# Low halves of projections taken from PSUM, and one pair of probabilities in eight on VectorE

## The diff under test

ACT no longer writes the float32 copy for the pieces o, qk and v, only the high part (for x it still does). DVE takes the low part of o and v as PSUM minus high part, and of qk as (PSUM plus bias) minus high part in one instruction. The PSUM buffer of such a piece is therefore given back to PE by DVE (bg_lo) and not by ACT (bg_hi). The joining of the two half maxima of all eight row blocks is a reduction over one source instead of a maximum of two sources. DVE makes p_lo of slot 3 alone, POOL the other seven of a head, and DVE normalises the head's output after the piece in slot 7 instead of before it.

```diff
--- before.py
+++ after.py
@@ -72,12 +72,12 @@
 RING = 4
 R32 = 2
 LAG = 3
-DVE_PAIRS = (3, 7)
+DVE_PAIR = 3
+POOL_PAIRS = tuple(r for r in range(8) if r != DVE_PAIR)
 SM_HALVES = 2 * GPB
 
 SM_AT = ((0, 1, 2), (3, 4, 5), (6, 7), (8, 9), (10, 11), (12, 13), (14, 15), ())
 ROW_AT = 7
-POOL_PAIRS = tuple(r for r in range(8) if r not in DVE_PAIRS)
 
 
 def prologue(nc, ctx, t, dram):
@@ -368,7 +368,6 @@
     r_lo = sem("r_lo")
     wk_free = sem("wk_free")
 
-    NPL, NDV = len(POOL_PAIRS), len(DVE_PAIRS)
     HEAD_DMAS = 6
     HEADS_OF_SLOT = H // NST
     R_TILE = KC + 3 * KC
@@ -524,10 +523,12 @@
                     before = order[n - 2] if n >= 2 else None
                     if before and before[0] == "p":
                         pe.wait_ge(gated_done, b * 8 + before[1] + 1)
+                    elif before and before[0] == "x":
+                        pe.wait_ge(bg_hi, b * NSP + sp_at[before] + 3)
                     elif before:
-                        pe.wait_ge(bg_hi, b * NSP + sp_at[before] + 3)
+                        pe.wait_ge(bg_lo, b * NSP + sp_at[before] + 1 + R32)
                     else:
-                        pe.wait_ge(bg_hi, b * NSP + n + 1)
+                        pe.wait_ge(bg_lo, b * NSP + R32)
                 if kind == "o":
                     if task[2] == 0:
                         pe.wait_ge(o_ready, b * (2 * H) + 2 * H - 1 + task[1])
@@ -588,10 +589,10 @@
 
             def use_pair(b, h, r):
 
-                if r in DVE_PAIRS:
-                    pe.wait_ge(lo_dve, b * (NDV * H) + NDV * h + DVE_PAIRS.index(r) + 1)
+                if r == DVE_PAIR:
+                    pe.wait_ge(lo_dve, b * H + h + 1)
                 else:
-                    pe.wait_ge(lo_pool, b * (NPL * H) + NPL * h + POOL_PAIRS.index(r) + 1)
+                    pe.wait_ge(lo_pool, b * (7 * H) + 7 * h + r + 1 - (r > DVE_PAIR))
                 if r % 4 == 0:
                     pe.wait_ge(raw_done, b * (2 * H) + 2 * h + r // 4 + 1)
                 if r == 0 and h == 12:
@@ -679,13 +680,17 @@
 
         @block.scalar
         def _(act):
-            def for_split(n, done, src, places, **func):
-
-                nc.scalar.activation(r32[n % R32][:], src, ACT.Identity, **func)
+            def high_of(done, places, **func):
+
                 for piece, place in places:
                     ins = nc.scalar.activation(place, piece, ACT.Identity, **func)
                 ins.then_inc(done, 1)
 
+            def for_split(n, done, src, places, **func):
+
+                nc.scalar.activation(r32[n % R32][:], src, ACT.Identity, **func)
+                high_of(done, places, **func)
+
             def norm_vectors(batch):
 
                 for k, ab in enumerate((t["ln_a"], t["ln_b"])):
@@ -706,16 +711,17 @@
 
                 act.wait_ge(bg_lo, b * NSP + s + 1)
                 src = bg[n % 2][:]
-                if kind in ("o", "x"):
-                    if kind == "x" and task[1:] == (0, 0):
+                if kind == "x":
+                    if task[1:] == (0, 0):
                         act.wait_ge(ab_ready, b * 2 + 4)
-                    for_split(s, bg_hi, src, [(src, h_hi[task[1]][:, task[2], :])],
-                              **(norm_args(task[2]) if kind == "x" else {}))
+                    for_split(s, bg_hi, src, [(src, h_hi[task[1]][:, task[2], :])], **norm_args(task[2]))
+                elif kind == "o":
+                    high_of(bg_hi, [(src, h_hi[task[1]][:, task[2], :])])
                 elif kind == "qk":
                     c, u = task[1:]
-                    for_split(s, bg_hi, src, [(src, qk_hi[:, c, u * TILE:(u + 1) * TILE])], **qk_args(c))
+                    high_of(bg_hi, [(src, qk_hi[:, c, u * TILE:(u + 1) * TILE])], **qk_args(c))
                 else:
-                    for_split(s, bg_hi, src, v_hi(src, *task[1:]))
+                    high_of(bg_hi, v_hi(src, *task[1:]))
 
             def empty_pv(b, h, half):
                 act.wait_ge(pv_done, b * (8 * H) + 8 * h + 4 * (half + 1) + RING)
@@ -875,7 +881,17 @@
             def split_bg(b, task):
 
                 dve.wait_ge(bg_hi, b * NSP + sp_at[task] + 3)
-                low_of(sp_at[task], bg_lo, {"o": norm_low, "x": norm_low, "qk": qk_low, "v": v_low}[task[0]](*task[1:]))
+                src = bg[bg_at[task] % 2][:]
+                if task[0] == "x":
+                    low_of(sp_at[task], bg_lo, norm_low(*task[1:]))
+                elif task[0] == "qk":
+                    (x, hi, lo), = qk_low(*task[1:])(src)
+                    nc.vector.scalar_tensor_tensor(out=lo, in0=x, scalar=t["cols"][:, C_QK + task[1]:C_QK + task[1] + 1],
+                                                   in1=hi, op0=ALU.add, op1=ALU.subtract).then_inc(bg_lo, 1)
+                else:
+                    for x, hi, lo in {"o": norm_low, "v": v_low}[task[0]](*task[1:])(src):
+                        ins = nc.vector.tensor_tensor(lo, x, hi, ALU.subtract)
+                    ins.then_inc(bg_lo, 1)
 
             def residual(b, n, product, full, value, free, free_value):
 
@@ -891,8 +907,7 @@
                 nc.vector.reduce_max(half_max[:, e, s // 2, s % 2:s % 2 + 1], s_max[s % 3][:], AX_X).then_inc(sm_free, 1)
                 if s == SM_HALVES - 1:
                     dve.wait_ge(sm_free, b * (SM_HALVES * H) + SM_HALVES * h + SM_HALVES + 1)
-                    nc.vector.tensor_tensor(row_max[:, e, :], half_max[:, e, :, 0], half_max[:, e, :, 1],
-                                            ALU.max).then_inc(both_done, 1)
+                    nc.vector.reduce_max(row_max[:, e, :], half_max[:, e, :, :], AX_X).then_inc(both_done, 1)
                     dve.wait_ge(both_done, b * H + h + 1)
                     nc.vector.tensor_scalar(neg_max[:, e, :], row_max[:, e, :], -1.0 / M_UNIT, None,
                                             ALU.mult).then_inc(max_done, 1)
@@ -924,14 +939,8 @@
                         if h + 1 < H or not last:
                             for s in SM_AT[r]:
                                 take_max(b, h + 1, s)
-                        if r == 0 and h:
-                            low_part(b, h - 1, 7)
-                        if r == 4:
-                            low_part(b, h, 3)
-                        if r == 7:
-                            if h:
-                                normalise(b, h - 1, 1)
-                            normalise(b, h, 0)
+                        if r == DVE_PAIR + 1:
+                            low_part(b, h, DVE_PAIR)
                         task = filled(h, r, 1)
                         if task and task[0] == "p":
                             n, k = task[1], bg_at[task]
@@ -939,6 +948,10 @@
                         task = filled(h, r, 2)
                         if task and task[0] != "p" and (done_in_last(task) or not last):
                             split_bg(b, task)
+                        if r == 7:
+                            if h:
+                                normalise(b, h - 1, 1)
+                            normalise(b, h, 0)
                         if not last:
 
                             if h in (1, 2) and r in (2, 3, 6, 7):
@@ -946,7 +959,6 @@
                                 statistics(b + 1, h - 1, [g])
                             if (3, 4) <= (h, r) < (4, 4):
                                 normalise_x(b + 1, h - 3, [r % TG])
-                low_part(b, H - 1, 7)
                 normalise(b, H - 1, 1)
 
 
```

## The computation

```python
qkv = (h @ Wqkv + bqkv).reshape(B, L, 3, H, HD)       # H = 16 heads, HD = 32
q, k, v = jnp.moveaxis(qkv, 2, 0)
attn = jnp.einsum('blhd,bmhd->bhlm', q, k) * HD ** (-0.5)
attn = jax.nn.softmax(attn, axis=-1)
out = jnp.einsum('bhlm,bmhd->blhd', attn, v).reshape(B, L, D)
return out @ Wproj + bproj
```

## Baseline

| what | value |
|---|---|
| time before, median of 3 | 3010.1 us (3006.67 to 3014.77) |
| span of the profiled execution | 3009.1 us |
| PE / DVE / ACT / POOL busy, whole span | 90% / 69% / 38% / 36% |
| POOL, p_lo, 128x1024 | x384, 2045 ns each |
| DVE, p_lo, 128x1024 | x128, 1862 ns each |
| DVE, row maxima of a 128x512 block in PSUM | x1024, 682 ns each |
| ACT, exponential of 128x512 | x1024, 604 ns each |

### Profiler output for the unedited kernel

The page is one execution under the profiler, slowest core; times in us unless marked ns, Lnnn a source line. Parts: engine busy times, 40 slices in busy tenths (PEclk is TensorE's granted clock), DMA queues, the critical chain, the costliest instruction groups (busy, mean ns, idle before and its releaser), DMA issues. The chain is left out here.

```text
span 3009.1 us, 53747 instructions
## 1 busy us (share of the span) xinstructions
PE 2700.5 (90%) x19682; PEld 1429.5 (48%) x19896; DVE 2071.3 (69%) x3366; ACT 1142.4 (38%) x2047; POOL 1071.1 (36%) x600
## 2 busy tenths in 40 slices
PE   8678889779988889887776999999999999999997
PEld 5344555445554455544443444444444444444443
DVE  2459999899989999999976746533655445534554
ACT  1344756556655666645543312111122112111211
POOL 0126566556656566666651012100310012100310
PEclk7789999889999899998778999999999999999999
DMA  6022000210012000120005310010001000110001
GB/s 254 2 70 72 18 22 22 83 50 18 22 49 79 28 23 19 49 80 22 23 12 180 113 47 1 36 36 1 8 8 64 1 1 8 36 36 1 8 8 63
DMA packets 48838, 125.56 MB, mean 42 GB/s; under 512 B 9224, under 2 KB 9352, under 8 KB 43164
## 3 DMA queue, kind: packets, MB, share of 16 engines
q1 hardware_dynamic: 48576, 122.02, 12.5%
HBM read 75.70 MB, written 21.05 MB: 32 GB/s over the span
## 5 line engine op out<-in xcount | busy, mean ns | idle before, releaser
L815 POOL TENSOR_TENSOR p_lo<-p 128x1024 f16<-128x1024 f32 x384 | 781.9, 2045 | 603.0 <-ACT p L741 600.8
L741 ACT ACTIVATE p<-s_exp 128x512 f32<-128x512 f32 x1024 | 559.7, 604 | 398.7 <-PE s_exp L585 396.4
L891 DVE TENSOR_REDUCE half_max<-s_max 128x1 f32<-128x512 f32 x1024 | 655.4, 682 | 79.6 <-PE s_max L565 71.2
L1223 ACT ACTIVATE fr<-hid,cols 128x512 f32<-128x512 f32 x256 | 175.9, 687 | 967.2 <-PE hid L1173 965.3
L565 PE MATMUL s_max<-k_st,q_st 96*128 96x512 f16 x1024 | 421.0, 415 | 117.2 <-DVE half_max L891 96.6
L1306 DVE CAST a_hi<-fr 128x512 f16<-128x512 f32 x256 | 123.7, 483 | 565.3 <-ACT fr L1223 560.2
L1274 POOL TENSOR_TENSOR frstd<-fvar_eps,minus_half 128x4 f32<-128x4 f32 x25 | 25.5, 1022 | 1080.3 <-DVE fvar_eps L1336 1080.3
L1173 PE MATMUL hid<-fh_hi,wf_hi 128*128 128x512 f16 x1024 | 388.8, 380 | 6.7 <-DVE fh_lo L1308 6.7
L1173 PE MATMUL hid<-fh_hi,wf_lo 128*128 128x512 f16 x1024 | 388.6, 379 | 4.0 <-issue 0.2
L1188 PE MATMUL acc<-wf_hi,a_lo 128*128 128x512 f16 x1024 | 388.1, 379 | 3.0
L1188 PE MATMUL acc<-wf_hi,a_hi 128*128 128x512 f16 x1024 | 388.1, 379 | 0.0
(11 more groups left out here) (156 smaller groups left out, 3569.1 us busy)
## 6 DMA issues: line engine op xcount, KB each, us to landing
stage<-in_ada SPq DMA_DIRECT2D x12, 1024.0 KB, 8.5
xr<-in_x SPq DMA_DIRECT2D x40, 256.0 KB, 3.6
x_dram<-xr SPq DMA_DIRECT2D x40, 256.0 KB, 2.4
fx<-x_dram SPq DMA_DIRECT2D x10, 1024.0 KB, 4.8
fgates<-in_w SPq DMA_DIRECT2D x10, 1024.0 KB, 4.8
xt<-in_x SPq DMA_DIRECT2D x8, 1024.0 KB, 10.4
q_st<-qk_hi SPq DMA_DIRECT2D x128, 64.0 KB, 2.0
k_st<-qk_hi SPq DMA_DIRECT2D x128, 64.0 KB, 2.0
```

Source lines behind the costliest of these rows:

```text
L741: nc.scalar.activation(p32[r % RING][:, i % 2, :], s_exp[i % 2][:], ACT.Exp, scale=SCALE).then_inc(exp_done, 1)
L815: nc.gpsimd.tensor_tensor(p_lo[r % RING][:].rearrange("p c n -> p (c n)"), flat, flat.bitcast(BF16)[:, 1::2], ALU.subtract).then_inc(lo_po ...
L891: nc.vector.reduce_max(half_max[:, e, s // 2, s % 2:s % 2 + 1], s_max[s % 3][:], AX_X).then_inc(sm_free, 1)
L1223: nc.scalar.activation(r32[n % 4][:], src, func, bias=bias, scale=scale).then_inc(r32_full, 1)
```

## Measured

The edit cost 1.1% of the run time.

The change makes the kernel slower: 3044.0 us median of four runs (3038.6 to 3050.7) against 3010.0 us (3006.7 to 3014.8), a ratio of 1.0111 with a 95% interval of 1.0098 to 1.0124. The prediction was 2886 us. Nearly all of the difference lies in the attention stage: the first instruction of the feed-forward stage on ACT starts at 1602.5 us before and at 1628.9 us after, 26.4 us later, and the span of the profiled execution grows by 27.7 us (3009.1 to 3036.8 us).

What follows compares the result with a forecast made beforehand. DVE was taken to bound the attention stage, with PE the next limit; 64 heads gaining 2.1 us each save 134 us, held PSUM buffers cost 10 us: 3010 - 134 + 10 = 2886 us, between 2830 and 2950.

Steps and rivals of the forecast that it cites:

- DVE as the limit: Attention stage: DVE is the busiest engine, 414 of 450 us (92%), the rest being small waits for PE.
- what it is relieved of: DVE per head: p_lo 1.75 us, joining of maxima 0.65, qk low part 0.65, o and v 0.3; together 3.3 us.
- hand the limit to PE: Attention stage: PE becomes the next limit, a head settling at 19.7 us, a gain of 2.1 us.
- The joining with one source: DVE's joining of maxima: an estimated 0.2 us with one source instead of 859 ns, 0.65 us less per head.
- The held PSUM buffer: Attention stage, mainly o pieces: holding the PSUM buffer until DVE has read it costs an estimated 10 us in all.
- POOL's capacity: POOL's seven subtractions, 14.3 us per head, plus the bias additions fit into 19 us, with thinner slack.
- The strongest way to the other side: Attention stage: POOL's seven subtractions and DVE's later PSUM release make PE wait, 0.5 us per head, 3042 us; slower 0.05.

## Looking back

### Why the prediction was wrong

The prediction said 2886 us, a gain of 124 us; measured were 3044.0 us, a loss of 34 us. The main cause is that DVE's short instructions at the end of a head grew longer while POOL's subtraction ran beside them: with one of them, o_sum, made a reduction, the kernel took 2977.9 us, 66 us less. The second cause is the PSUM buffer that is given back later: with it given back as before, the kernel took 3011.6 us, 32 us less.

**DVE as the limit, and what it is relieved of: right in sign, but not what counts.** DVE was 92% busy in the stretch of the attention stage that the prediction read (750 to 1200 us), and the instructions that were removed or shortened did get shorter: in 39 heads p_lo fell by 79.2 us, qk_lo by 25.5 us and row_max by 26.9 us, 131.6 us in all, or 3.4 us a head where 3.05 us had been counted for these three. Counted with o and v, DVE was to be relieved of 3.3 us in each of 64 heads, 211 us; its busy time over the span fell by 16.8 us. It did not hand the limit to PE either, as the prediction had it: in the same stretch DVE is still 400 of 450 us busy.

**The step that failed: the durations of all other instructions were taken as fixed.** The prediction read that the old joining of maxima took 859 ns because it had two sources in SBUF while POOL worked, and then did not ask which other instructions have two such sources. The normalising of a head's output does, twice a head: o_sum adds the two halves of the product with v, and o_rows multiplies the sum by the inverse of the row's total. They took 262 and 292 ns because POOL mostly had nothing to do there: the low part of the last of a head's eight slots was DVE's, so POOL paused between two heads. With that low part on POOL they took 988 and 724 ns, in the last sequence up to 1.97 us each, one POOL subtraction (1.89 us at the least) after the other, and there the stretch from the joining of the maxima to the end of the normalising grew from 2.7 to 7.4 us. Together with neg_max (the scaling of the joined maxima, right behind them) and the normalising of x this gave back 105.9 of the 131.6 us. The Trainium skill, "SBUF — State Buffer", section "Who interferes with whom", says that a DVE instruction with two SBUF inputs contends with a GpSimd instruction that reads SBUF, and that a tensor_reduce never does; the traces agree with both: 256 to 1971 ns for the addition in the changed kernel, 388 to 400 ns for the reduction in its place.

**That this is the main cause was shown three ways.** With only the new division (seven of eight low parts on POOL) put on the kernel before, it took 3055.7 us instead of 3011.1 us. With the change, but DVE's one subtraction of a head that of the last slot instead of the fourth, it took 2959.2 us, part of which may be a higher granted clock (0.93 instead of 0.90 in the stage). And with the change as it is, but o_sum as a reduction over one source, it took 2977.9 us instead of 3044.0 us. O_rows, which still has two sources there, took 975 ns where its least is 291 ns; what the time would be with that wait gone too was not tried, nor the reduction together with the o buffers given back early, so the 158 us between 2886 and 3044 us are not accounted for in full.

**The joining with one source saved less than it seemed.** The joining fell from 859 to 170 ns, but neg_max, right behind it, rose from 514 to 691 ns: 0.69 us less and 0.18 us more. In the heads of the last sequence neg_max now meets the POOL subtraction that the joining used to wait out (1.20 and 0.17 us before, 0.17 and 1.00 us after).

**The held PSUM buffer was mis-sized.** The prediction put the later release of the buffer at 10 us in all. Pieces of o (the transposes of the last sequence's output) follow each other every slot, and PE in its fixed order waited 30.2 + 7.5 = 37.7 us for DVE's low part before it could fill the buffer again, where before it did not wait. With the o pieces back on ACT's copy the change took 3011.6 us, 32 us less. With the old division of the low parts (six on POOL, two on DVE) as well, it took 2986.3 us with the o pieces on ACT's copy and 3013.3 us with them straight from PSUM, 22 us more once each is set against the runs of before beside it.

**POOL's capacity: right.** Seven subtractions of 2022 ns are 14.2 us a head, PE waited 10.7 us for POOL's low parts in the whole stage, and with the same load in other slots the kernel took 2959.2 us. The strongest way to the other side that the prediction named, 3042 us, named the buffers' late release rightly, but otherwise had POOL's seven subtractions in a row make PE wait, which they hardly do. That its time comes within 2 us of the measured one is luck.

**The rest of the change is good.** Without the new division and with the o pieces through ACT's copy the kernel took 2986.3 us, 20 us less than before. DVE's busy time fell by 18.8 us there, so what DVE really saved came back about one to one; little was saved, since o_sum still took 604 ns on average against 294 ns before.

### What to carry to other kernels

Before work goes from DVE to POOL, list DVE's instructions that read two SBUF tensors (and its short tensor_scalar ones, of which neg_max waited here) and look at what POOL does while they run: if they are short only because POOL pauses there, moving work into that pause can cost up to one POOL instruction for each of them (here up to 1.97 us for an addition of 0.26 us). Where POOL must have a pause, put it where DVE's chain of short two-source instructions is, or rewrite such an addition as a reduction over one source. Then count DVE's busy time again, with the longer instructions in it, before a saving is believed. And a buffer that is given back by a later engine in the chain costs most where pieces follow each other without a slot between: PE waited 37.7 us for the o pieces' buffers and not at all for those of q, k and v.

### What the hardware showed that was not expected

- A one-source tensor_scalar of 128x8 (neg_max) waits as well: 171 ns at the least, 486 ns median and 1571 ns at the most in the changed kernel. The Trainium skill, "VectorE: DVE Perf Modes", section "What auto-detection actually checks", lets a single source and a destination in SBUF with even sizes take the mode of two ports. That would fit if the second port is the one that POOL reads through; no run here tests it.
- Several short DVE instructions in a row do not share one wait: each lasted about one POOL subtraction (1.97, 1.80 and 1.89 us), while the reciprocal between them took 0.16 us, and the fourth, started after POOL's last subtraction, took 0.29 us.
- The form of one short instruction, twice a head, was worth 66 us of 3044 us. Its mean fell from 1124 to 392 ns, which over 128 of them is 94 us of DVE time, of which o_rows took 25 us back (99.7 to 124.8 us).
